# Two mixture-of-experts layers: the last batch of tokens is routed between units

## The edit

In the first layer a new first table, from two batches, gives units 0 to 8 (FEW = 9); a second, from three batches, gives units 9 to 16, and the last one the other 22. The units begin as soon as the graph stage's matmuls are done; batch 3 is normalised, turned (in pairs of tiles), chosen, ranked and placed between units, and GpSimd scatters the y of units 0 to 3 before batch 3's rows and the others after them. In the second layer the dense units are cut in two, `lead` = 8 ahead of the routed 39 and 8 behind them; batch 3 is routed between the units, and GpSimd's order stays (all four batches, then all y). For dense units the first fp16 part moves from VectorE to ScalarE (`a_parts`). The additions of the returned y (`ADDS`) go behind the last four dense units. The pad rows are written after unit 16's load. The diff, cut:

```diff
--- before.py
+++ after.py
...
+FEW = 9
...
+        self.lead = self.dense // 2
+        self.steps = ((0, FULL, NB2 - 1), (FULL, UNITS - FULL, NB2)) if shared else ((0, FEW, 2), (FEW, FULL - FEW, 3), (FULL, UNITS - FULL, NB2))
...
 
+    def unit(self, n):
+
+        return n - self.lead if 0 <= n - self.lead < UNITS else None
+
+    def tokens(self, n):
+
+        return n if n < self.lead else n - UNITS
+
...
-        if u == 0:
-            for i in range(NB2 - 1):
-                after(sp, self.s_in[i], 2 * BT * 16)
-            after(sp, self.s_tab, 1)
+        for k, (lo, _, batches) in enumerate(self.steps):
+            if u == lo:
+                for i in range(self.steps[k - 1][2] if k else 0, batches):
+                    after(sp, self.s_in[i], 2 * BT * 16)
+                after(sp, self.s_tab, k + 1)
         if u == FULL:
-            after(sp, self.s_in[NB2 - 1], 2 * BT * 16)
-            after(sp, self.s_tab, 2)
             after(sp, self.s_pads, 16 * R)
             after(sp, self.s_spare, 16)
...
+        for u in range(u0, u1):
             self.sp_unit(sp, u)
-            if u == XR:
+            if u == FULL - 1:
                 self.sp_pads(sp)
...
+    def p_turn_late(self, pe, a):
+
+        nc, n = self.core.nc, 2 * (NB2 - 1) + a
+        after(pe, self.s_xl, n + 1)
+        after(pe, self.s_xt, n)
+        for h in range(2):
+            for t in range(TPG):
+                mm = nc.tensor.transpose(self.turned_late[:, h, t * P:(t + 1) * P],
+                                         self.xr_of(NB2 - 1)[:, a * TPG + t, h * P:(h + 1) * P], self.core.id16[:, :])
+        mm.then_inc(self.s_rt.sem, 1)
+
+    def a_turned_late(self, act, a):
+
+        i = NB2 - 1
+        after(act, self.s_rt, 2 * i + a + 1)
+        self.core.nc.scalar.activation(self.xt[:, i % self.nxt, :, a * GW:(a + 1) * GW], self.turned_late,
+                                       ACT.Copy).then_inc(self.s_xt.sem, 1)
+
+    def p_turn_pair(self, pe, j):
+
+        nc, i = self.core.nc, NB2 - 1
+        after(pe, self.s_xl, 2 * i + j // 2 + 1)
+        after(pe, self.s_xt, 2 * i + j)
+        if j == 0:
+            after(pe, self.s_read, i - 1)
+        for h in range(2):
+            for t in range(UT):
+                mm = nc.tensor.transpose(self.turned_pair[:, h, t * P:(t + 1) * P],
+                                         self.xr_of(i)[:, j * UT + t, h * P:(h + 1) * P], self.core.id16[:, :])
+        mm.then_inc(self.s_rt.sem, 1)
+
+    def a_turned_pair(self, act, j):
+
+        i = NB2 - 1
+        after(act, self.s_rt, 2 * i + j + 1)
+        after(act, self.s_lg, i)
+        self.core.nc.scalar.activation(self.xt[:, 0, :, j * UW:(j + 1) * UW], self.turned_pair, ACT.Copy).then_inc(self.s_xt.sem, 1)
...
+    def v_table(self, dve, k):
 
         nc, V = self.core.nc, self.core.V
-        lo, n = (FULL, UNITS - FULL) if last else (0, FULL)
-        after(dve, self.s_tot, 2 if last else 1)
-        V.link(nc.vector.tensor_scalar(self.tot[:, :], self.totals[last], 1.0 / UW, None, ALU.mult))
+        lo, n = self.steps[k][0:2]
+        last = k + 1 == len(self.steps)
...
+    def a_parts(self, act, v):
+
+        after(act, self.s_ge, v + 1)
+        if v >= 4:
+            after(act, self.s_y, v - 3)
+        self.core.nc.scalar.activation(self.hh[:, v % 4, :], self.h32[:, v % 4, :], ACT.Copy, scale=HS).then_inc(self.s_hha.sem, 1)
...
+        if u is None:
+            after(dve, self.s_hha, 2 * self.tokens(v // 2) + v % 2 + 1)
+        else:
+            nc.vector.tensor_scalar(self.hh[:, v % 4, :], self.h32[:, v % 4, :], HS, None, ALU.mult).then_inc(self.s_hh.sem, 1)
+            after(dve, self.s_hh, 2 * u + v % 2 + 1)
...
+    def p_begin(self, pe):
+
+        self.p_transpose(pe, 0)
+        self.p_transpose(pe, 1)
+        self.p_firsts(pe, 0, 0)
+        self.p_firsts(pe, 0, 1)
...
                         load(len(LOADS) + n - NB * NQ + 2)
+                sp.dma_start(core.kernel[:, :], io["L1_gnn_kernel"]).then_inc(core.s_par, 16)
+                sp.dma_start(core.beta[:, :], io["L1_gnn_beta"]).then_inc(core.s_par, 16)
+                for h in range(2):
+                    sp.dma_start(core.bias[h:h + 1, :], io["L1_gnn_bias"][None, :]).then_inc(core.s_bias, 16)
                 sp.wait_ge(s_edge, len(LOADS))
+                sp.wait_ge(s_m2, NB * NQ)
+                moe.sp_units(sp, 0, XR)
                 sp.wait_ge(s_pe, NB * NQ)
                 sp.wait_ge(s_num, NB)
                 for n in range(4):
                     sp.dma_start(core.columns(n), io["adj"][n]).then_inc(core.s_ahead[n], 16)
-                sp.dma_start(core.kernel[:, :], io["L1_gnn_kernel"]).then_inc(core.s_par, 16)
-                sp.dma_start(core.beta[:, :], io["L1_gnn_beta"]).then_inc(core.s_par, 16)
-                for h in range(2):
-                    sp.dma_start(core.bias[h:h + 1, :], io["L1_gnn_bias"][None, :]).then_inc(core.s_bias, 16)
-                moe.sp_units(sp)
+                moe.sp_units(sp, XR, UNITS)
...
                 moe.pool_scatter(pool, 0)
-                for i in range(1, NB2):
-                    moe.pool_scatter(pool, i)
-                for u in range(UNITS):
+                moe.pool_scatter(pool, 1)
+                moe.pool_scatter(pool, 2)
+                for u in range(4):
+                    moe.pool_y(pool, u)
+                moe.pool_scatter(pool, LATE)
+                for u in range(4, UNITS):
                     moe.pool_y(pool, u)
 
...
+                moe.a_gelus(act, 0)
+                moe.a_units(act, 0, 1)
+                moe.a_normalise(act, LATE, 0)
+                moe.a_hi(act, LATE, 0)
+                moe.a_normalise(act, LATE, 1)
+                moe.a_hi(act, LATE, 1)
+                moe.a_units(act, 1, 3)
+                for j in range(TPG):
+                    moe.a_turned_pair(act, j)
+                    moe.a_units(act, 3 + j, 4 + j)
+                moe.a_units(act, 7, 9)
+                moe.a_tanh(act, LATE)
+                moe.a_units(act, 9, moe.jobs)
...
+                    if n == NB * NQ - 8:
+                        moe.p_totals(pe, 0)
...
+                pe.wait_ge(s_num, NB - 1)
+                moe.p_begin(pe)
                 pe.wait_ge(s_num, NB)
-                moe.p_units(pe, 0, 2)
-                moe.p_totals(pe, True)
-                moe.p_units(pe, 2, moe.jobs)
+                moe.p_units(pe, 0, 1)
+                moe.p_totals(pe, 1)
+                moe.p_units(pe, 1, 3)
+                for j in range(TPG):
+                    moe.p_turn_pair(pe, j)
+                    moe.p_units(pe, 3 + j, 4 + j)
+                moe.p_logits(pe, LATE)
+                moe.p_units(pe, 7, 8)
+                moe.p_rank(pe, LATE)
+                moe.p_units(pe, 8, 11)
+                moe.p_totals(pe, 2)
+                moe.p_units(pe, 11, moe.jobs)
...
+                    if n == NB * NQ - 5:
+                        moe.v_table(dve, 0)
...
                 moe.v_place(dve, 2)
+                moe.v_turned(dve, 0)
+                moe.v_turned(dve, 1)
                 sums(NB - 1)
+                moe.v_begin(dve)
                 add_pu(NG - 1)
-                moe.v_norm(dve, 3)
-                for a in range(2):
-                    moe.v_normalise(dve, 3, a)
-                for a in range(2):
-                    moe.v_lo(dve, 3, a)
-                moe.v_table(dve, False)
-                moe.v_choose(dve, 3)
-                moe.v_place(dve, 3)
-                moe.v_units(dve, 0, 4)
-                moe.v_table(dve, True)
-                moe.v_units(dve, 4, moe.jobs)
+                moe.v_norm(dve, LATE)
+                moe.v_units(dve, 0, 1)
+                moe.v_lo(dve, LATE, 0)
+                moe.v_lo(dve, LATE, 1)
+                moe.v_units(dve, 1, 2)
+                moe.v_table(dve, 1)
+                moe.v_units(dve, 2, 7)
+                moe.v_choose(dve, LATE)
+                moe.v_units(dve, 7, 9)
+                moe.v_place(dve, LATE)
+                moe.v_units(dve, 9, 12)
+                moe.v_table(dve, 2)
+                moe.v_units(dve, 12, moe.jobs)
...
-    ADDS = {4: ((0, 0),), 5: ((0, 1),), 6: ((1, 0),), 7: ((1, 1),), 8: ((2, 0),), 9: ((2, 1),), 10: ((3, 0), (3, 1)),
-            11: ((4, 0), (4, 1)), 12: ((5, 0), (5, 1)), 13: ((6, 0), (6, 1), (7, 0), (7, 1))}
+    LATE = NB2 - 1
+    ADDS = {12: ((0, 0), (0, 1)), 13: ((1, 0), (1, 1)), 14: ((2, 0), (2, 1)),
+            15: tuple((g, k) for g in range(3, NG) for k in range(2))}
...
+                moe.a_gelus(act, 0)
+                moe.a_units(act, 0, 1)
+                moe.a_normalise(act, LATE, 0)
+                moe.a_hi(act, LATE, 0)
+                moe.a_units(act, 1, 2)
+                moe.a_normalise(act, LATE, 1)
+                moe.a_hi(act, LATE, 1)
+                moe.a_units(act, 2, 4)
+                moe.a_turned_late(act, 0)
+                moe.a_units(act, 4, 5)
+                moe.a_turned_late(act, 1)
```

(148 more changed lines are left out.)

69 lines of the change are left out of this document (26 added, 43 removed).

## The program it belongs to

```python
x = x + gnn0(_layernorm(x), h0, a, temp, adj)      # masked attention over a 4096 x 4096 adjacency
x = x + ffn0(_layernorm(x))                        # top 2 of 8 experts, 128 -> 512 -> 128
x = x + gnn1(_layernorm(x), adj, kernel, bias, beta)  # row-normalised (adj + beta) @ x @ kernel
x = x + ffn1(_layernorm(x))                        # shared expert + top 2 of 8 experts

def ffn0(x, Wg, bg, W1, b1, W2, b2):
    top_w, top_i = top_k(x @ Wg + bg, 2)
    w = one_hot_sum(top_i, softmax(top_w))         # (4096, 8), two non-zeros per token
    return sum(w[:, e:e+1] * (gelu(x @ W1[e] + b1[e]) @ W2[e] + b2[e]) for e in range(8))

def ffn1(x, ...):
    return gelu(x @ W1s + b1s) @ W2s + b2s + routed(x)   # routed: as ffn0, other weights, no gate bias
```

## Baseline

| | before |
|---|---|
| median of 3 runs | 1222.25 us |
| profiled execution: its own time, span of its profile | 1222.07 us, 1220.3 us |
| busy: TensorE, VectorE, ScalarE, GpSimd | 1047.4, 965.0, 750.4, 390.3 us |
| first layer: graph stage's last matmul, expert units | ends 550.9 us, 580.7 to 718.7 us |
| second layer: graph stage's last matmul, routed units, dense units | ends 997.8 us, 1023.4 to 1159 us, 1159 to 1217.4 us |
| a unit in the steady flow: TensorE, VectorE | 3.2 us a routed one, 2.97 us a dense one; 2.55 us of work |
| VectorE on batch 3 of the first layer: norm, first table, choice, place | 3.1, 4.9, 4.1, 1.6 us |

### Its profile

The page is one execution under the profiler, slowest core; times in us unless marked ns, Lnnn a source line. Parts: engine busy times, 40 slices in busy tenths (PEclk is TensorE's granted clock), DMA queues, the critical chain, the costliest instruction groups (busy, mean ns, idle before and its releaser), DMA issues. The chain is left out here.

```text
span 1220.3 us, 39283 instructions
## 1 busy us (share of the span) xinstructions
PE 1047.4 (86%) x15577; PEld 986.5 (81%) x15577; DVE 965.0 (79%) x2080; ACT 750.4 (61%) x1403; POOL 390.3 (32%) x415
## 2 busy tenths in 40 slices
PE   4289999999999999891799953989989865899996
PEld 4289999999999999891588842889989864788885
DVE  6499989998778997885678848666878675788887
ACT  3376676877786889451466636755665533566653
POOL 2451111110100007066766640000063626666610
PEclk9999999999999999995899985989999996899998
DMA  7479747786147615555332206569889822332141
GB/s 267 169 280 352 276 186 286 280 323 235 46 161 263 227 46 167 198 198 183 97 115 77 78 20 212 197 240 384 326 343 333 338 87 79 113 82 81 53 157 53
DMA packets 61453, 232.16 MB, mean 190 GB/s; under 512 B 11744, under 2 KB 24208, under 8 KB 40412
## 3 DMA queue, kind: packets, MB, share of 16 engines
q1 hardware_dynamic: 52188, 212.72, 48.1%
q0 software_dynamic: 9088, 16.94, 4.1%
HBM read 206.09 MB, written 25.35 MB: 190 GB/s over the span
## 5 line engine op out<-in xcount | busy, mean ns | idle before, releaser
L1366 PE MATMUL banks<-rowops,bytes 128*128 128x130 f16 (+1 forms) x8192 | 474.9, 220 | 33.2 <-DVE bytes L1477 33.2
L1366 PEld LDWEIGHTS banks<-rowops,bytes 128*128 128x128 fp8e4 x8192 | 472.5, 97 | 34.7 <-issue 27.3
L1250 ACT ACTIVATE pos<-f1g,col_steep 128x512 fp8e4<-128x512 f32 x512 | 321.2, 712 | 52.6 <-DVE bytes L1471 51.1
L2049 PE MATMUL banksb<-row_bytes,ah 128*128 128x129 f16 x1536 | 145.3, 226 | 9.8 <-DVE al L1907 9.7
L2049 PE MATMUL banksb<-row_bytes,al 128*128 128x129 f16 x768 | 140.8, 223 | 0.0
L763 ACT ACTIVATE ah<-banksb,b1b 128x256 f32<-128x256 f32 x220 | 92.1, 470 | 70.6 <-PE banksb L863 70.6
L2049 PEld LDWEIGHTS banksb<-row_bytes,ah 128*128 128x128 f16 x1536 | 123.8, 100 | 12.0 <-DVE al L1907 11.1
L1199 POOL TENSOR_TENSOR vd<-wide,col_wd 128x512 f32<-128x512 f32 x16 | 20.8, 1301 | 232.7 <-DVE wide L1525 186.2
L879 PE MATMUL banksb<-weights,row_bytes 128*128 (+1 forms) x880 | 94.5, 223 | 0.0
L487 POOL DMA_INDIRECT y_tok<-rowops,adj x78 | 80.4, 1030 | 43.1 <-ACT rowops L776 28.3
L763 ACT ACTIVATE rowops<-banks,b1a 128x256 f32<-128x256 f32 x156 | 65.2, 470 | 46.6 <-PE banks L863 46.6
(11 more groups left out here) (385 smaller groups left out, 1963.9 us busy)
## 6 DMA issues: line engine op xcount, KB each, us to landing
adj<-in_adj SPq DMA_DIRECT2D x70, 1024.0 KB, 5.4
x<-in_adj SPq DMA_DIRECT2D x26, 1024.0 KB, 6.8
wide<-in_adj SPq DMA_DIRECT2D x26, 1024.0 KB, 5.9
bytes<-in_adj SPq DMA_DIRECT2D x26, 1024.0 KB, 5.5
more_columns<-in_adj SPq DMA_DIRECT2D x12, 1024.0 KB
adj<-x_rows SPq DMA_DIRECT2D x39, 130.0 KB, 2.2
row_bytes<-x_rows SPq DMA_DIRECT2D x39, 130.0 KB, 2.2
wfb<-in_L_ffn_W SPq DMA_DIRECT2D x18, 256.0 KB, 6.3
```

The lines of the kernel that those rows point to most:

```text
L1250: ins = nc.scalar.activation(pos[:, n % 2, i, :], f1g[:, kg % 2, :], ACT.Sigmoid, bias=steep[:, jt:jt + 1], scale=STEEP, saturate=False)
L1366: mm = nc.tensor.matmul(sums_of(kg, t, o), m[:, n % RING, j, t * P:(t + 1) * P], operand(k, q, j, o, h), start=first, stop=last, skip_grou ...
L2049: mm = nc.tensor.matmul(sums[g % 2][t], a[:, n % RING, j, t * P:(t + 1) * P], ry[:, q * CJ + j, h, :], start=False, stop=(q == NQ - 1 and ...
```

## Timing with the edit

The edit cost 3.2% of the run time.

The kernel after the change takes 1263.78 us (median of 4 runs, 1259.81 to 1267.31) against 1223.27 us of the kernel before beside it (4 runs, 1222.0 to 1226.79). The ratio is 1.032, with a 95% interval of 1.0287 to 1.0352: slower by some 40 us. The profiled execution took 1264.68 us, and its span is 1262.9 us.

The account below looks back on a forecast made before the run. TensorE's timeline was taken as the bound, its unit loads held by GpSimd's queue: some 50 us of filled gaps, mostly given back; first layer 6 us later, second 12 earlier, net 6, taken as 5: 1217 us, range 1204 to 1230.

Parts of the forecast that it names:

- The filled gaps: TensorE's idle between graph stage and first unit, both layers: filled with units, worth some 50 us alone.
- the ring of unit rows: Unit u's rows wait for unit u-8's y behind batch three's scatter (23.5 us); gives back most of the gain.
- the placing: VectorE places batch three between units, then its scatter starts: near 600 us in first layer, 1038 in second.
- some 5 us of waits: First layer, VectorE before batch three is placed: allowance beside 15 us routing, 3 sums and additions, 25 units' parts.
- the forecast's sum: Both layers together: first 6 us later, second 12 us earlier, net 6 us less; 5 taken.
- what follows the ring's wait: First layer, after TensorE resumes near 630 us (before: 627): last table's 4.5 us stall follows; layer 6 us later.
- The last table's stall of 4.5 us: First layer: the stall at the last table now comes after the ring's wait; 4.5 us.
- Second layer: Routed unit 8's rows at 1068, 33 units end at 1174, eight dense at 1198; end 1208 against 1220, 12 earlier.
- The additions gathered behind the last dense units: Second layer's end: ten additions of 0.7 us and a store, from 1198 to 1208 us.
- The other side: Both layers: ScalarE waits put placings 6 us later, ring stalls grow as much, 1229 us; slower overall given 0.24.

## Looking back

### Why the prediction was wrong

The prediction was 5 us faster (1217 us, range 1204 to 1230); the kernel became some 40 us slower.

**The main cause.** The filled gaps came back as waits at the ring of unit rows, almost in full. Unit u's rows are loaded into the place of unit u-8's, so the load waits until GpSimd has scattered that unit's y. GpSimd works its queue in order, and there batch 3's scatter (23 us in the first layer, 24 in the second) stands ahead of y 4 in the first layer and of y 0 in the second. That scatter can't start until VectorE has placed the batch, which it now does between units: 61 and 55 us after the graph stage's end. TensorE therefore stands 29.45 us in the first layer and 19.57 us in the second, 49 us, as much as the two filled gaps had been expected to give. With only GpSimd's order changed (eight y ahead of the scatter in the first layer and four in the second) 20.6 of the 40 us were gone (1243.19 us), which shows that the order of that queue alone makes about half of the loss. The first layer's part of the change alone cost 26 us, the second's alone 17.

The Trainium skill, page "Perfetto Trace Analysis", section "Tensor Engine Instruction (MATMUL, LD_WEIGHTS)", says that the execution queues of ScalarE, VectorE and GpSimd are strictly first in, first out. The trace agrees for GpSimd: y 4 was issued 0.30 us after the last rows of batch 3, at 641.93, and nothing was issued in the 21.64 us in which GpSimd stood for the placing.

**Right: the gaps close.** First layer: TensorE began units 2.91 us after the graph stage, where it had stood for most of 30 us.

**Right in kind, wrong in size: the placing.** This is the step that failed. "Placing" is VectorE's last step for batch 3, behind which the scatter can start. The forecast had the ring and its queue right, but priced the placing too early. It was forecast at 600 us in the first layer: the graph stage's end, then 43 us of VectorE's work (15 for the routing, 3 for sums, 25 for ten units), and "some 5 us of waits". Measured, it came at 618. The work was right: VectorE was busy 41.9 us in that stretch. The two other terms were not. The graph stage itself ended 6.6 us later (557.5 against 550.9), and the waits were 19 us (60.9 − 41.9), not 5. By VectorE's list of waits, 9.8 of them were for ScalarE's gelu, some 4 for the first two units' turned rows and 1.5 for batch 3's own scaled rows. Routing between units is a chain over three engines (VectorE's norm, ScalarE's scaling, TensorE's turn, ScalarE's copy, TensorE's logits, VectorE's choice), and its links stand in each engine's queue between the steps of units. One link in the second layer: ScalarE stood 4.37 us for batch 3's norm ahead of a dense unit's activation, and TensorE so stood 6.28 us at 1048. In the second layer the placing was forecast 40 us after the graph stage and came after 55.2, of which VectorE worked 33.9; 16.5 of the 21.3 us in which it didn't, it waited for the first fp16 part of dense units, which the change had moved to ScalarE; the forecast's 40 us name no wait for it. The late placing went straight into the ring: unit 12's rows, forecast at 629 behind a placing at 600, let TensorE go on at 647.8 behind a placing at 618. In all, TensorE went on 18 us later than forecast in the first layer and 15 us later, counted from the graph stage's end, in the second: 33 of the some 48 us between the forecast's sum (6 us shorter) and the spans (42.6 us longer).

**Wrong: what follows the ring's wait.** The 29 units behind it in the first layer, 91.7 us before, were forecast about 3 us longer (3 of the sum's 6; the last table's stall of 4.5 us, which the forecast puts there, is by itself more than that) and took 104.8, 13.1 more: 7 us of idle time (stalls of 4.60 us at the last table and of 2.20 us at unit 17's rows, whose load stood behind the pad writes) and 6 us in which the same number of matmuls (1199 against 1198) were slower, 97.1 us against 91.1, at a granted clock of 0.93 against 1.00. In the first 12 us behind the wait it was 0.85. In all, the first layer's units took 27.3 us longer instead of the forecast 6: 17.7 us more idle time and 9.65 us more of busy matmuls.

**Second layer.** Forecast 12 us shorter, it came 10.6 us longer from the graph stage's end to the end of the span (233.1 against 222.5). Of the 22.6 us between, 15 are the placing; 6 lie between the ring's wait and the last matmul (136.1 us against 130 forecast, a second wait for rows of 2.62, again behind the pad writes, among them); and 2 behind the last matmul (11.7 us, with 10 forecast). The additions gathered behind the last dense units, which the forecast had, make 8.8 us more of a tail than before (11.7 against 2.9).

**The other side was named, too small.** The prediction's strongest way to a slower time was just this, both placings late by waits for ScalarE, priced at 6 us each and 1229 us. They were late by 18 and 15 us.

**Left open.** The second graph stage took between 273.5 and 285.6 us in the profiles of these kernels, and no run tells why. With GpSimd's better order 20 us of loss were left, in the first graph stage (5.8), the first layer's units (9.0) and the tail (8.9), less 3.2 in the second layer; what the interleaved steps cost in them was read from the traces only, and no run took them out. No run gave only the dense units' fp16 part back to VectorE, or only the pad writes their old place. A longer ring, batch 3's routing brought forward into the graph stage, and the additions spread over the dense units were not tried.

### What to carry to other kernels

Work that is moved into a gap takes the place of something in a queue. Before pricing the gap, list what the moved work now stands ahead of in every in-order queue that it touches, and give that queue's entries in the order in which their inputs are ready: here four more y ahead of a scatter that wasn't ready fitted into time in which GpSimd had only stood, and a wait of 29.45 us fell to 8.68. When a chain of small steps over several engines is laid between other work, price its waits too (VectorE was busy 42 of 61 us here), not only the sum of its steps.

### What of the hardware was not expected

Almost the same matmuls cost more here where they came in pieces with gaps between: in the first layer 1690 of them were busy 142.8 us at a mean granted clock of 0.84, where 1688 had taken 133.2 at 0.89. Behind the long wait, in which the clock was granted 0.54, it was 0.85 in the next 12 us and 0.94 in the 92.6 us after, whereas the last 91.7 us of the first layer before the change, with 0.6 us idle, had 1.00. But the sum of idle time doesn't tell the price. With GpSimd's order changed the first layer's units had 35.7 us of idle time, almost the 34.6 of before, and their matmuls still took 141.1 us, at 0.88. What differs is where the idle time lies: before, 26.6 of the 34.6 us lay in the one stretch between graph stage and units, with only 49 matmuls in it (550.9 to 580.7, granted clock 0.56); after the change 491 matmuls fall into the first 60.9 us, which hold 15.2 us of idle time in many pieces, at 0.83. That the pieces are what lowered the clock is read from the order in time alone; no run changed the clock by itself.
